# Two heads by 512 queries in the later attention stages, and one output normalisation run by ScalarE a stage on

### Which function is being tuned?

```python
# x (8, 1024, 128), adj (1024, 1024); for every one of the 8 batches:
q, k, v = x @ Wq.T + bq, x @ Wk.T + bk, x @ Wv.T + bv       # 4 heads of 32
scores = clip(q . k / sqrt(32), -10, 10)                    # keys in 8 chunks of 128
scores = where(adj == 0, -10, scores)
attn = softmax(scores within each chunk of 128 keys)
ctx = sum over chunks of attn @ v
x = layernorm(x + layernorm(ctx @ Wo.T + bo + x) * gamma + beta)
# second layer, one head
Wh = x @ W
e = leaky_relu(Wh @ a[:128] + (Wh @ a[128:]).T)
h = elu(softmax(where(adj > 0, e, -inf)) @ Wh)
out = layernorm(x + h)                                      # the output normalisation
```

### What was edited?

In batches 1 to 7 a tile of the attention stage now holds two heads by 512 queries in place of one head by 1024, as batch 0 has it. Sums and products with v wait for half a chunk and are issued in the order shown. The statistics of both halves of the output are taken in the next attention stage, followed by one variance over all eight tiles, its reciprocal root on ScalarE and a shift on VectorE. The normalisation itself moves from VectorE (eight `tensor_scalar`, L902) to ScalarE (eight `Identity` activations) at the start of the `layers` stage of the next batch. The last batch keeps the normalisation on VectorE.

```diff
+        LATER_R_AT = {4 * j + 8: j for j in range(NT - 2)}
+        LATER_SCALE_AT = {4 * j + 8: j for j in range(NT - 2)}
...
-        TAIL_ACT = {0: ("elu", 6), 1: ("rstd", 0), 2: ("elu", 7), 11: ("rstd", 1)}
-        TAIL_DVE = {0: ("join", 6), 1: ("out", 0), 3: ("join", 7), 7: ("stats", 1), 8: ("variance", 1),
-                    12: ("out", 1)}
+        TAIL_ACT = {0: ("elu", 6), 2: ("elu", 7), 26: ("out_rstd", 0)}
+        TAIL_DVE = {1: ("join", 6), 3: ("join", 7), 12: ("stats", 0), 14: ("stats", 1),
+                    18: ("variance_all", 0), 30: ("shift", 0)}
...
+            def out_tiles(i, which):
+
+                act.wait_ge(out_shift_ready, i + 1)
+                act.wait_ge(out_stored, i * 32 + 16)
+                for t in which:
+                    b = slice(t * P, (t + 1) * P)
+                    ins = act.activation(out_sb[:, b], h1[:, b], ACT.Identity, bias=out_shift[:, t:t + 1],
+                                         scale=out_rstd[:, t:t + 1])
+                    if t % (NT // 2) == NT // 2 - 1:
+                        ins.then_inc(out_ready, 1)
...
                 if not last:
-                    save_xT(i + 1)
-                rstd_of(i * 4 + 1)
+                    save_xT(i + 1, 0)
+                if i:
+                    out_tiles(i - 1, range(0, 3))
+                if not last:
+                    save_xT(i + 1, 1)
+                if i:
+                    out_tiles(i - 1, range(3, NT))
+                rstd_of(i * 3 + 1)
...
-            def scores(i, j, h):
-                g = j * HEADS + h
+            def scores(i, j, half, pair):
+                g = j * HEADS + 2 * half + pair
...
-                for half in range(NH):
-                    s = slice(half * HALF, (half + 1) * HALF)
-                    mm = pe.matmul(ps[g % 2][:, s], k_st[:, h, j * P:(j + 1) * P], q_st[:, h, s],
-                                   start=True, stop=True)
+                for h in (2 * pair, 2 * pair + 1):
+                    if g < 2:
+                        pe.wait_ge(k_stacked[h], i * 4 * 16)
+                    mm = pe.matmul(ps[pair][:, h % 2 * HALF:(h % 2 + 1) * HALF], k_st[:, h, j * P:(j + 1) * P],
+                                   q_st[:, h, half * HALF:(half + 1) * HALF], start=True, stop=True)
...
                 def sums(j, half):
-                    if i == 0:
-                        pe.wait_ge(probs_ready, j * HEADS + 2 * half + 2)
-                    elif half == 0:
-                        pe.wait_ge(probs_ready, i * NT * HEADS + (j + 1) * HEADS)
+                    pe.wait_ge(probs_ready, i * NT * HEADS + j * HEADS + 2 * half + 2)
...
+                    j = g // HEADS - 1
+                    if g % HEADS == 0:
+                        if j > 0:
+                            times_v(j - 1, 1)
+                        if 0 <= j < NT:
+                            sums(j, 0)
+                    elif j >= 0:
+                        sums(j, 1)
+                        times_v(j, 0)
...
                 end("join", NT - 3)
-                end("stats", 0)
-                end("variance", 0)
+                if last:
+                    end("stats", 0)
+                    end("variance", 0)
                 return end
```

More of the change, by code:

```diff
@@ L117, in build @@
         neg_max = sb("neg_max", [P, NT])
+        out_rstd = sb("out_rstd", [P, NT])
+        out_shift = sb("out_shift", [P, NT])
         den = sb("den", [P, NT])
@@ L241, in build @@
         h_read = sem("h_read")
+        out_shift_ready = sem("out_shift_ready")
         out_ready = sem("out_ready")
@@ L303, in _ @@
                     stack(i + 1)
-                store(i, 0)
+                if i:
+                    store(i - 1, 0)
+                    store(i - 1, 1)
                 if i < B - 2:
                     load_x(i + 2)
-                store(i, 1)
+            store(B - 1, 0)
+            store(B - 1, 1)
             sp.wait_ge(out_stored, 32 * B + 16)
@@ L374, in rstd_of, with save_xT @@
                 act.activation(dst[:, w], ln_var[:, w], ACT.Exp, scale=-0.5).then_inc(rstd_ready, 1)
-            def save_xT(i):
-                for half in range(NH):
-                    s = slice(half * HALF, (half + 1) * HALF)
-                    act.wait_ge(xT_ps, i * 2 + half + 1)
-                    act.activation(xT[:, s], ps[0][:, s], ACT.Copy).then_inc(xT_ready, 1)
+            def save_xT(i, half):
+                s = slice(half * HALF, (half + 1) * HALF)
+                act.wait_ge(xT_ps, i * 2 + half + 1)
+                act.activation(xT[:, s], ps[0][:, s], ACT.Copy).then_inc(xT_ready, 1)
+            def out_tiles(i, which):
[7 more added lines that the diff above has]
+                        ins.then_inc(out_ready, 1)
             def high_part(i, n):
@@ L428, in first_layer @@
                         log_sums(LOG_AT[g])
-                    if g in R_AT:
-                        inverse(R_AT[g])
+                    inverse_at = LATER_R_AT if i else R_AT
+                    if g in inverse_at:
+                        inverse(inverse_at[g])
                 inverse(NT - 2)
@@ L442, in layers @@
                 if not last:
-                    save_xT(i + 1)
-                rstd_of(i * 4 + 1)
+                    save_xT(i + 1, 0)
[3 more added lines that the diff above has]
+                    save_xT(i + 1, 1)
+                if i:
+                    out_tiles(i - 1, range(3, NT))
+                rstd_of(i * 3 + 1)
                 act.wait_ge(shift_ready, i + 1)
-                act.wait_ge(rstd_ready, i * 4 + 1)
+                act.wait_ge(rstd_ready, i * 3 + 1)
                 for t in range(NT // 2, NT):
@@ L460, in layers @@
                     save_v(i + 1, ps_rest)
-                rstd_of(i * 4 + 2, dst=rstd_x[:, :, 0])
+                rstd_of(i * 3 + 2, dst=rstd_x[:, :, 0])
                 if not last:
@@ L499, in second_end @@
                                    ).then_inc(elu_ready, 1)
+                elif step == "out_rstd":
+                    rstd_of(i * 3 + 3, dst=out_rstd)
                 elif step == "rstd":
-                    rstd_of(i * 4 + 3 + n, slice(n * NT // 2, (n + 1) * NT // 2))
-            save_xT(0)
+                    rstd_of(i * 3 + 3 + n, slice(n * NT // 2, (n + 1) * NT // 2))
+            save_xT(0, 0)
+            save_xT(0, 1)
             act.wait_ge(wT_ps, 2)
@@ L535, in _ @@
             layers(B - 1, True)
-            for step in TAIL_ACT.values():
+            for step in (("elu", 6), ("rstd", 0), ("elu", 7), ("rstd", 1)):
                 second_end(B - 1, *step)
@@ L610, in probs @@
                 def probs(j, h, half):
-                    if i == 0:
-                        return slot(j * HEADS + 2 * half + h // 2)[:, h % 2 * HALF:(h % 2 + 1) * HALF]
-                    return slot(j * HEADS + h)[:, half * HALF:(half + 1) * HALF]
+                    return slot(j * HEADS + 2 * half + h // 2)[:, h % 2 * HALF:(h % 2 + 1) * HALF]
                 def times_v(j, half):
@@ L652, in first_layer @@
                     elif g < NT * HEADS:
+                        for pair in range(2):
+                            scores(i, g // HEADS, g % HEADS // 2, pair)
+                    if i == 0:
                         for n in (g, g + 1):
[L654 to L660, removed]
+                            j, piece = divmod(n - HEADS - LAG, HEADS)
+                            if j >= 0 and piece < 2:
+                                sums(j, piece)
+                            elif j >= 0:
+                                times_v(j, piece - 2)
+                        continue
+                    j = g // HEADS - 1
[4 more added lines that the diff above has]
+                            sums(j, 0)
+                    elif j >= 0:
+                        sums(j, 1)
+                        times_v(j, 0)
             def layers(i, last):
@@ L746, in layers @@
                     if t == NT - 1 and not last:
-                        scores(i + 1, 0, 0)
+                        scores(i + 1, 0, 0, 0)
                     times_wh(t - 1)
                 if not last:
-                    scores(i + 1, 0, 1)
+                    scores(i + 1, 0, 0, 1)
                 times_wh(NT - 1)
@@ L830, in first_layer @@
                     dve.wait_ge(exp_ready, i * NT * HEADS + g + 1)
[L831 to L841, removed]
+                    s = slice(g % HEADS // 2 * HALF, (g % HEADS // 2 + 1) * HALF)
+                    heads = slot(g).rearrange("p (h q) -> p h q", q=HALF)
+                    dve.scalar_tensor_tensor(out=heads, in0=heads, scalar=LO,
+                                             in1=clip_t[:, j:j + 1, s].broadcast_to([P, 2, HALF]),
+                                             op0=ALU.max, op1=ALU.min).then_inc(probs_ready, 1)
+                    scale_at = LATER_SCALE_AT if i else SCALE_AT
+                    if g in scale_at:
+                        scale(i, scale_at[g])
                     if i == 0 and g in BIAS_DVE:
```

(16 more changed lines are left out.)

### What does the profiler show before the change?

How to read it: one execution, slowest core, us unless ns; L and a number is a source line. 1 busy time by engine, 2 the same in 40 slices (tenths; PEclk the granted TensorE clock), 3 DMA queues, 4 the chain that set the end, 5 groups by cost and what they waited for, 6 DMA issues and landing times.

```text
span 802.8 us, 13841 instructions
## 1 busy us (share of the span) xinstructions
PE 724.9 (90%) x5077; PEld 420.9 (52%) x5085; DVE 722.0 (90%) x1499; ACT 649.0 (81%) x892; POOL 64.1 (8%) x84
## 2 busy tenths in 40 slices
PE   6699999998989998999899999899899998899795
PEld 4222684347833477336763378433683347733485
DVE  2799989999899988998989988999889999899786
ACT  5798698978889788896988969887788978889484
POOL 0101010100101001010000101010010100101000
PEclk9899999999999999999999999999999999999788
DMA  7434474336624295243752446434662428615100
GB/s 260 111 76 80 99 168 88 73 73 151 142 69 93 55 199 130 55 86 82 166 131 53 92 106 158 93 70 76 148 149 59 92 54 184 143 25 96 27 1 26
DMA packets 40978, 81.11 MB, mean 101 GB/s; under 512 B 6096, under 2 KB 23504, under 8 KB 40912
## 3 DMA queue, kind: packets, MB, share of 16 engines
q0 software_dynamic: 10368, 37.75, 23.0%
q1 hardware_dynamic: 29680, 42.29, 22.0%
q10 hardware_dynamic: 864, 0.20, 0.2%
HBM read 8.92 MB, written 4.19 MB: 16 GB/s over the span
## 4 chain that ended last, share of the span: by engine, by line
PE 37%; DVE 31%; ACT 17%; issue 8%; DMA 5%; SPq 0%; DVEq 0%; ACTq 0%; POOLq 0%
DVE p_sb L838 8%; DVE e_sb L838 6%; PE ps_u L738 5%; PE ps_rest L644 5%; ACT p_sb L474 5%; PE ps_u L629 5%; PE ps L726 5%; ACT p_sb L468 4%; DMA acc<-u_sb 4%; PE ps L589 4%; DVE u_sb L819 3%; ACT p_sb L407 2%; PE ps L602 2%; DVE u_sb L902 2%; DVE p_sb L956 2%
## 5 line engine op out<-in xcount | busy, mean ns | idle before, releaser
L407 ACT ACTIVATE p_sb<-ps 128x1024 f32<-128x1024 f32 x184 | 179.0, 1027 | 14.5 <-PE ps L589 7.8
L838 DVE SCALAR_TENSOR_TENSOR p_sb<-p_sb,clip_t 128x1024 f32<-128x1024 f32 x161 | 188.7, 1222 | 0.0
L589 PE MATMUL ps<-q_st,k_st 128*128 128x512 f32 x448 | 142.2, 429 | 12.0 <-ACT p_sb L407 7.5
L629 PE MATMUL ps_u<-p_sb,v_sb 128*32 128x512 f32 x736 | 119.8, 598 | 10.6 <-DVE acc L819 6.0
L589 PEld LDWEIGHTS ps<-q_st,k_st 128*128 128x128 f32 x448 | 73.8, 190 | 105.2 <-ACT p_sb L407 65.1
L738 PE MATMUL ps_u<-u_sb,p_sb 128*128 128x128 f32 x1024 | 124.9, 276 | 0.0
L644 PE MATMUL ps_rest<-p_sb,ones 128*32 128x512 f32 x736 | 122.6, 603 | 0.0
L738 PEld LDWEIGHTS ps_u<-u_sb,p_sb 128*128 128x128 f32 x1024 | 120.3, 192 | 1.3
L468 ACT ACTIVATE p_sb<-p_sb,sd_col 128x1024 f32<-128x1024 f32 x64 | 73.2, 1144 | 24.0 <-DVE row_max L956 24.0
L726 PE MATMUL ps<-ident,p_sb 128*128 128x128 f32 x512 | 70.0, 280 | 20.9 <-ACT p_sb L474 20.5
L416 ACT ACTIVATE u_sb<-ps_rest 128x1024 f32<-128x1024 f32 (+1 forms) x72 | 66.7, 926 | 25.6 <-PE ps_rest L644 25.6
(11 more groups left out here) (119 smaller groups left out, 908.6 us busy)
## 6 DMA issues: line engine op xcount, KB each, us to landing
acc<-u_sb POOLq DMA_DIRECT2D x40, 512.0 KB, 4.5
q_st<-u_sb SPq DMA_DIRECT2D x112, 128.0 KB, 2.3
k_st<-u_sb SPq DMA_DIRECT2D x112, 128.0 KB, 2.4
xb_sb<-rows POOLq DMA_DIRECT2D x16, 512.0 KB, 5.0
xb_sb<-x_sb POOLq DMA_DIRECT2D x16, 512.0 KB, 6.0
x_sb<-in_x SPq DMA_DIRECT2D x8, 512.0 KB, 4.2
out_dram<-u_sb SPq DMA_DIRECT2D x16, 256.0 KB, 2.3
u_sb<-in_adj SPq DMA_DIRECT2D x4, 512.0 KB, 8.6
```

What stands on the lines that cost most here:

```text
L407: act.activation(slot(g), ps[g % 2][:], ACT.Exp, scale=SCALE).then_inc(exp_ready, 1)
L589: mm = pe.matmul(ps[g % 2][:, s], k_st[:, h, j * P:(j + 1) * P], q_st[:, h, s], start=True, stop=True)
L629: mm = pe.matmul(ps_u[d, s], v_sb[:, j, d], probs(j, h, half), start=True, stop=True)
L838: dve.scalar_tensor_tensor(out=slot(g), in0=slot(g), scalar=LO, in1=clip_t[:, j, :], op0=ALU.max, op1=ALU.min).then_inc(probs_ready, 1)
```

### How long did it take before?

| what | value |
|---|---|
| median of 3 runs | 805.67 us (804.76 to 808.86) |
| the profiled execution, its time | 804.69 us |
| the profiled execution, its span | 802.8 us |
| PE / DVE / ACT / POOL busy | 724.9 / 722.0 / 649.0 / 64.1 us |
| chain that ended last | PE 37%, DVE 31%, ACT 17%, issue 8%, DMA 5% |
| exponentials, L407 (184 + 72 instructions) | 179.0 + 72.1 us |
| clips, L838 (161 + 63 instructions) | 188.7 + 75.1 us |
| mean granted clock | 0.972 |

### What happened to the run time?

Run time went down by 1.5%.

The changed kernel takes 793.88 us (793.56 to 795.50, 4 runs) where the kernel before took 805.21 us beside it (804.08 to 808.86). The ratio is 0.9852, 95% interval 0.9822 to 0.9883: faster by 1.5%. The profiled execution spans 791.7 us, 11.1 us less than before.

What follows compares the result with a forecast made beforehand. VectorE was taken to bound the attention stage, with TensorE a second bound just behind. Entrance 1.4 us and exit 0.6 us make 2.0 us a boundary, times seven 14 us: 805.7 - 14 = 791.7 us, range 784 to 801.

Steps and rivals of the forecast that it cites:

- Off VectorE's list: Attention stage, each of seven boundaries: eight output tiles and one variance leave VectorE, 2.7 us less work, 1.4 us counted.
- The exit by half chunks: End of the attention stage: sums by half chunks bring the last products with v forward, 0.6 us a boundary.
- ScalarE's tiles: Start of the layers stage: eight added tiles, about 0.37 us each, fit ScalarE's idle times, costing at most 0.2 us.
- The way to a slower kernel: Attention stage: earlier product with v stalls for the scale, 0.2 us in each of 56 chunks; 811 us, slower chance 0.06.

### Why was the prediction right?

It forecast 791.7 us within 784 to 801 us; measured were 793.9 us. The way and the main cause were right. One of the two terms of its sum came to nothing, and part of the closeness is luck, as told below.

The main cause of the gain is the output normalisation taken off VectorE. Its list of clips and scales was full from the first tile to the last, and in each of seven batch boundaries eight tiles of 128 by 128, 2.2 us by their rows, stood in it. With these tiles alone put back on VectorE in the changed kernel, among the last clips of the stage, it took 805.7 us, ratio 0.9992 (0.9976 to 1.0008) to the kernel before. With the end of the batch alone changed it took 795.0 us, ratio 0.9854 (0.9832 to 0.9877), against 0.9852 for the whole change.

**Off VectorE's list: right.** The prediction put 2.7 us less work a boundary, and counted 1.4 us of it, because VectorE would now wait for exponentials and TensorE was a second bound close behind. With the end of the batch alone changed, the stage from the first exponential to the last sum fell by 1.36 us (57.01 to 55.65). The third attention stage shows how. The first clip starts 1.50 us earlier, VectorE works 47.43 us from there to the last clip instead of 48.31, and it waits 1.40 us where it waited 0.18. So 2.4 us of work went, 1.50 + 0.88 - 1.22 = 1.16 us are left at the last clip, and the time from there to the last sum fell by another 0.20 us. The work was put 0.3 us too large. The 1.4 us were a judgement and no sum, so that they came out to 0.04 us is in part luck. The place was one tile off as well: the wait was expected ahead of the third clip, which waits 0.1 us, while 1.0 us lies ahead of the second. The Trainium skill, "Perfetto Trace Analysis", Identifying the Most-Contended Engine, says to optimise the engine of the highest occupancy first, and to judge TensorE by its share of peak and the busy share of its weight loads, not by its busy matmuls. Before, VectorE stood at 90% and TensorE's weight loads at 52%, so by these two shares VectorE was the engine to relieve; the trace agrees, as the work taken off it gave time. A further 1.65 us taken off it gave only 0.17 us a stage.

What was not tried is the kernel before with the eight tiles alone taken off VectorE and the statistics and variances left in their places. That the tiles are the larger part rests on their 2.1 of the 2.4 us and on the kernel with them put back.

**The exit by half chunks: this is the step that failed.** The prediction added 0.6 us a boundary for sums and products with v issued by half chunks. With the tiles and the order alone changed, the exit (from the end of the last clip to the last sum) did shorten, from 5.97 to 5.48 us, but the kernel took 806.6 us, ratio 1.0008 (0.9993 to 1.0023), and a stage 57.17 us against 57.01. The last clip came 0.65 us later. Together with the new end of the batch it gave 0.0 us. The term is 0.0 us, not 0.6; seven times 0.6 is 4.2 us of the forecast 14. The loss comes from the inverse, moved ahead of an exponential: it makes TensorE wait 0.26 us in six chunks of a stage, so a chunk takes 6.23 in place of 5.96 us, and scores, exponentials and now and then a clip come late. With the inverse and the scale put back one tile that wait was gone in five of the six chunks, but the products then waited for the scale. With batch 0's order and tables in the changed kernel the last clip came at 49.88 us in place of 50.25, the exit took 0.4 us longer, and the stage took the same 55.66 us.

**ScalarE's tiles: right.** The output tiles on ScalarE were to cost at most 0.2 us a boundary, since they fit its idle times; the sum took none of it. The shortest layers stage was 37.74 us before and 37.75 us after. The trace shows 0.40 us a tile (five in 2.02 us), where 0.37 had been put from a row of four. From start to start it is 0.38 us, and 0.48 us for a single one. The Trainium skill, "ScalarE: Activation LUTs", Rules for kernel authors, says to budget about 0.3 us for an instruction and 0.83 ns for each element. An estimate from that page is 0.3 + 128 x 0.00083 = 0.41 us, and the trace agrees with it for a tile in a row.

**The way to a slower kernel.** It was said that the earlier product with v might wait for the scale in every chunk, by 0.2 us. With the early inverse and scale it waits 0.2 us once a stage, behind the last clip. With both put back one tile it does wait, by 0.98 us once and 0.2 to 0.3 us in three later chunks; a stage then took 57.21 us, and the single run 807.8 us. What the earlier inverse did cost, 0.26 us of TensorE in six chunks, was not among the ways named.

**What the sum did not have.** Seven stages give 9.8 us between the two traces, not 14. The measured difference of medians is 11.3 us. In the two profiled executions a further 2.4 us comes from TensorE's clock in the layers stages: four of them were lengthened in the one before and three, by less, in the one after. A start of the first attention stage 1.5 us later took 1.5 of it back. The clock is not peculiar to these two executions: its mean over a run was 0.967 to 0.977 in 26 runs of the kernel before and 0.976 to 0.981 in four runs of the changed one. So the change may well have a part in it, but which step of it is open. So the time came nearer to the forecast than the stages alone would have brought it, by something that the sum did not have, and that is luck.

### What carries over to other kernels?

Where one engine's list has no gap through a whole stage, small work put among its last tiles costs its full duration (1.9 us put back, last clip 1.94 us later): move it to an engine that idles at a known place, and check those idle times one by one. When two engines are equally full, expect only the part up to the second bound; here 1.65 us more off VectorE bought 0.17 us. An order that shortens the exit of a pipeline is worth nothing if it delays the last tile by as much, so read both points of the stage before adding the terms.

### What was not expected of the hardware?

TensorE's granted clock fell from 2.4 to 1.2 GHz for stretches of 3.4 us in all eight traces, and how many there were differed: six up to the last attention stage in the profiled execution before, three after, two to six in the six other kernels. Windows of the layers stage behind the third attention stage, first before, then after (share of each engine's busy time, then the clock, which is the column behind POOL; 0.50 is 1.2 GHz, and 0.81 a mean over a window in which it fell):

```profile
281.00:282.00 1.00, 1.00 (x12) 1.00 (x12) 0.58 (x5) 0.99 (x2) 0.00 (x0) 1.00 0.99 221
282.00:283.00 1.00, 0.93 (x6) 0.64 (x7) 0.67 (x2) 0.98 (x2) 0.00 (x0) 0.81 0.91 201
283.00:286.00 3.00, 3.00 (x16) 3.00 (x16) 2.02 (x4) 0.26 (x2) 0.00 (x0) 0.50 0.93 202
```

```profile
281.00:284.00 3.00, 2.82 (x23) 2.29 (x24) 2.58 (x4) 1.21 (x2) 0.00 (x0) 1.00 0.92 201
```

The clock fell at 282.62 us. TensorE was busy for 0.93 of the 1.00 us ahead of that (281.62 to 282.62), so no long idle time stood directly ahead of the fall. The layers stages with such a stretch took 38.60 to 39.18 us before and 38.00 to 38.58 us after, against 37.74 to 37.80 us for those without. The Trainium skill, "TensorE: Matmul & The Clock Gate", What's actually happening, describes two levels of 1.2 and 2.4 GHz, and the traces show these two alone. The mean clock of a run was 0.967 to 0.977 in 26 runs of the kernel before, 0.976 to 0.980 in ten runs with the tiles and the order alone changed, and 0.980 to 0.984 in ten runs with the output tiles put back on VectorE, though all three took the same time within 1 us by their medians. What sets how many stretches there are, and in which batches, was not settled.
